# Layer 1's q, k and v projections as sums of three products of rounded high and low parts, stacks of four heads, and a new stage order

## The diff under test

- Layer 1's x is split: `xh1` is the rounded copy of the transposed x (ScalarE), `xl1` the rest (VectorE). `Wq`, `Wk` and `Wv` of layer 1 are split in the same way once, ahead of the loop. Each projection adds high x high, low x high and high x low.
- The four v stages are now (half of the nodes) x (two kinds of edge), 512 columns each, in place of (all nodes) x (one kind).
- The stacks of layer 1 hold four heads, not eight: the second four are written over the first four once their scores are computed. The columns of `Wq`, `Wk`, `bq`, `bk` of layer 1 are permuted on the host so that a stack's first half holds the heads of the first four units.
- `x` is loaded straight into `xb`, `zf0` shares the buffer of `oT0`, and the new weights' inputs are staged in `A1`.
- The stages stand in a new order.

```diff
 ORDER_TEXT = """
-S0.7/1 Z1/3 load_xT/0 v1.0/2 T0.6/1 T0.7/1 load_adj/0 W1/3 load_xTf/1 m1/2 S1.0/2 r1/3 A0.1/1 v1.1/2 o0/1 h1/2
-O0/1 v1.2/2 S1.1/2 v1.3/2 v0/0 N0/1 X1/3 T1.0/2 S1.2/2 S1.3/2 b1/2 L0.0/1 T1.1/2 L0.1/1 F0/1 F1.0/3 T1.2/2 k0/0
-Y0/1 F1.1/3 S1.4/2 T1.3/2 m0/0 q0/0 F1.2/3 S1.5/2 S1.6/2 T1.4/2 A1.0.0/2 A1.0.1/2 A1.0.2/2 A1.0.3/2 F1.3/3
-S1.7/2 R0.0/0 T1.5/2 S0.0/0 R0.1/0 F2.0/3 T1.6/2 F2.1/3 T0.0/0 S0.1/0 R0.2/0 h0/0 S0.2/0 F2.2/3 T1.7/2 R0.3/0
-T0.1/0 F2.3/3 load_adjT/1 T0.2/0 x1/1 A1.1.0/2 S0.3/0 R0.4/0 S0.4/0 r2/3 q1/1 R0.5/0 k1/1 T0.3/0 A1.1.1/2
-load_x/0 A1.1.2/2 S0.5/0 R0.6/0 T0.4/0 V1/2 A0.0/0 S0.6/0 Y1/3 e0/0 A1.1.3/2 R0.7/0 T0.5/0
+v1.2/2 T0.7/1 load_xT/0 load_xTf/1 m1/2 v1.3/2 A0.1/1 Z1/3 o0/1 W1/3 load_adj/0 O0/1 b1/2 S1.0/2 S1.1/2 v0/0
+N0/1 r1/3 S1.2/2 S1.3/2 T1.0/2 L0.0/1 L0.1/1 X1/3 F0/1 h1/2 T1.1/2 k0/0 Y0/1 m0/0 F1.0/3 T1.2/2 q0/0 F1.1/3
+S1.4/2 T1.3/2 S1.5/2 F1.2/3 A1.0.0/2 e0/0 A1.0.1/2 S1.6/2 R0.0/0 S0.0/0 T1.4/2 h0/0 A1.0.2/2 A1.0.3/2 F1.3/3
+R0.1/0 S1.7/2 T0.0/0 T1.5/2 load_x/0 F2.0/3 S0.1/0 R0.2/0 T1.6/2 F2.1/3 T0.1/0 S0.2/0 R0.3/0 S0.3/0 F2.2/3
+T1.7/2 R0.4/0 T0.2/0 F2.3/3 T0.3/0 A1.1.0/2 S0.4/0 r2/3 A1.1.1/2 R0.5/0 x1/1 S0.5/0 A1.1.2/2 A1.1.3/2 A0.0/0
+load_adjT/1 T0.4/0 R0.6/0 V1/2 q1/1 S0.6/0 R0.7/0 T0.5/0 S0.7/0 v1.0/1 v1.1/1 k1/1 Y1/3 T0.6/0
 """
...
-        Qs1, Ks1 = (sb(a, [ST, Q, C, N], F32R) for a in ("Qs1", "Ks1"))
+        Qs1, Ks1 = (sb(a, [ST, Q, N], F32R) for a in ("Qs1", "Ks1"))
...
# DMA queue
+            def stack4(parts, dst, done, half):
+                for k in range(Q // 2):
+                    q = Q // 2 * half + k
+                    for b, part in enumerate(parts):
+                        sp.dma_start(dst[DH * b:DH * b + DH, k:Q:2, :].bitcast(F32),
+                                     part[DH * q:DH * q + DH, :, :].bitcast(F32)).then_inc(done[half], 16)
...
             def h1(n):
                 sp.wait_ge(q1_ready, n + 1)
                 sp.wait_ge(k1_ready, n + 1)
-                stack((qh1, ql1, qh1), Qs1, q1_stacked, 1)
-                stack((kh1, kh1, kl1), Ks1, k1_stacked, 1)
+                sp.wait_ge(first1_used, n + 1)
+                stack4((qh1, ql1, qh1), Qs1, q1_stacked, 1)
+                stack4((kh1, kh1, kl1), Ks1, k1_stacked, 1)
...
# ScalarE
+            nc.scalar.copy(wq1h[:, :, :], wq1_in)
+            nc.scalar.copy(wk1h[:, :, :], wk1_in)
+            nc.scalar.copy(wv1h[:, :, :, :], wv1_in).then_inc(w1h_ready, 1)
...
             def x1_(n):
                 act.wait_ge(xT1_psum, n + 1)
-                nc.scalar.copy(xT1[:, :, :], two(T1)).then_inc(xT1_ready, 1)
+                nc.scalar.copy(xh1[:, :, :], two(T1)).then_inc(xh1_ready, 1)
...
# VectorE
+            nc.vector.tensor_tensor(wq1l[:, :, :], wq1_in, wq1h[:, :, :].bitcast(F32), ALU.subtract)
+            nc.vector.tensor_tensor(wk1l[:, :, :], wk1_in, wk1h[:, :, :].bitcast(F32), ALU.subtract)
+            nc.vector.tensor_tensor(wv1l[:, :, :, :], wv1_in, wv1h[:, :, :, :].bitcast(F32), ALU.subtract)\
+                .then_inc(w1l_ready, 1)
...
+            def x1_(n):
+                dve.wait_ge(xh1_ready, n + 1)
+                low(xl1, T1, xh1).then_inc(xl1_ready, 1)
...
             def v1(n, r):
+                t, pair = r % 2, r // 2 * 2
                 dve.wait_ge(v1_psum, n * R + r + 1)
-                nc.vector.tensor_tensor(V1[:, r, :, :], two([O1, T1][r % 2]), bv[:, r, :, :].to_broadcast([P, T, D]),
+                nc.vector.tensor_tensor(V1[:, pair:pair + 2, t, :], two([O1, T1][r % 2]), bv[:, pair:pair + 2, 0, :],
                                         ALU.add).then_inc(v1_ready, 1)
 
             def S1_(n, u):
                 dve.wait_ge(scores1, n * U + u + 1)
+                if u % 4 == 3:
+                    nc.vector.memset(held[:, u:u + 1], 0.0).then_inc([first1_used, second1_used][u // 4], 1)
...
# TensorE
+            def split_mm(out_, highs, lows, first=True, last=True):
+                pairs = [p for (a, b), (al, bl) in zip(highs, lows) for p in ((a, b), (al, b), (a, bl))]
+                for k, (lhsT, rhs) in enumerate(pairs):
+                    done = mm(out_, lhsT, rhs, first and k == 0, last and k == len(pairs) - 1)
+                return done
...
+            def split_channels(bank_, wh, wl):
+                for o in range(2):
+                    cols = slice(P * o, P * o + P)
+                    last = split_mm(two(bank_)[:, o, :], [(wh[:, c, cols], xh1[:, c, :]) for c in range(C)],
+                                    [(wl[:, c, cols], xl1[:, c, :]) for c in range(C)])
+                return last
+
             def q1(n):
-                pe.wait_ge(xT1_ready, n + 1)
+                pe.wait_ge(xl1_ready, n + 1)
                 if later(n):
                     pe.wait_ge(exp1_ready, n * U - 1)
-                channels(S1, wq1, xT1).then_inc(q1_psum, 1)
+                else:
+                    pe.wait_ge(w1l_ready, 1)
+                split_channels(S1, wq1h, wq1l).then_inc(q1_psum, 1)
...
-                nodes([O1, T1][r % 2], [(xT1[:, c, :], wv1[:, r, c, :]) for c in range(C)]).then_inc(v1_psum, 1)
+                t, pair = r % 2, r // 2 * 2
+                tok = slice(P * t, P * t + P)
+                split_mm([O1, T1][r % 2][:, :],
+                         [(xh1[:, c, tok], wv1h[:, c, pair:pair + 2, :].rearrange("p r d -> p (r d)")) for c in range(C)],
+                         [(xl1[:, c, tok], wv1l[:, c, pair:pair + 2, :].rearrange("p r d -> p (r d)")) for c in range(C)])\
+                    .then_inc(v1_psum, 1)
...
# DMA queue
             def load_x(n):
                 if later(n):
-                    sp.wait_ge(xb_ready, n)
-                sp.dma_start(x_in[:, :, :], graph(x_v, n)).then_inc(x_loaded, 16)
+                    sp.wait_ge(x1_ready, n)
+                sp.dma_start(xb[:, :, :], graph(x_v, n)).then_inc(x_loaded, 16)
```

More of the change, by code:

```diff
@@ L97, in graph_layers_kernel @@
         ident = sb("ident", [P, P])
-        identb = sb("identb", [P, P], BF16)
         wq0, wk0, wv0 = (sb(f"w{a}0_sb", [P, C, D]) for a in "qkv")
         wf0 = sb("wf0", [P, 2 * C, D])
-        wq1, wk1, wo1 = (sb(f"w{a}1_sb", [P, C, D]) for a in "qko")
-        wv1 = sb("wv1_sb", [P, R, C, D])
+        wo1 = sb("wo1_sb", [P, C, D])
+        wq1h, wq1l, wk1h, wk1l = (sb(f"w{a}1{b}_sb", [P, C, D], F32R) for a in "qk" for b in "hl")
+        wv1h, wv1l = (sb(f"wv1{b}_sb", [P, C, R, D], F32R) for b in "hl")
         w1 = sb("w1_sb", [P, C, FF])
@@ L116, in graph_layers_kernel @@
         bqs = sb("bqs", [P, C])
-        x_in = sb("x_in", [P, T, D])
         adj_in = sb("adj_in", [P, T, N], I32)
@@ L134, in graph_layers_kernel @@
         h0 = sb("h0", [P, T, D])
-        zf0 = sb("zf0", [P, C, N])
+        zf0 = oT0
         y0 = h0
@@ L139, in graph_layers_kernel @@
         x1b = sb("x1b", [P, T, D])
-        xT1 = sb("xT1", [P, C, N])
+        xh1, xl1 = (sb(a, [P, C, N], F32R) for a in ("xh1", "xl1"))
         M1 = sb("M1", [P, T, R, T * P], BF16)
         qh1, ql1, kh1, kl1 = (sb(a, [P, C, N], F32R) for a in ("qh1", "ql1", "kh1", "kl1"))
-        Qs1, Ks1 = (sb(a, [ST, Q, C, N], F32R) for a in ("Qs1", "Ks1"))
+        Qs1, Ks1 = (sb(a, [ST, Q, N], F32R) for a in ("Qs1", "Ks1"))
         V1 = sb("V1", [P, R, T, D])
@@ L155, in graph_layers_kernel @@
         x2T = at1
+        stage = A1[:, :, :, :, :].rearrange("p r q t n -> p (r q t n)")
+        wv1_in = stage[:, 0:C * R * D].rearrange("p (c r d) -> p c r d", c=C, r=R)
+        wq1_in, wk1_in = (stage[:, (C * R + C * a) * D:(C * R + C * a + C) * D].rearrange("p (c d) -> p c d", c=C)
+                          for a in range(2))
         wf0_in = gT[:, 0:4, :].rearrange("p (c a) n -> p c (a n)", c=C)
@@ L176, in graph_layers_kernel @@
         ident_ready = sem("ident_ready")
-        identb_ready = sem("identb_ready")
         half_ready = sem("half_ready")
@@ L198, in graph_layers_kernel @@
         ffn0_psum, y0_ready, y0g_ready, x1_ready = sem("ffn0_psum"), sem("y0_ready"), sem("y0g_ready"), sem("x1_ready")
-        xT1_psum, xT1_ready, x1b_ready = sem("xT1_psum"), sem("xT1_ready"), sem("x1b_ready")
+        xT1_psum, xh1_ready, xl1_ready, x1b_ready = sem("xT1_psum"), sem("xh1_ready"), sem("xl1_ready"), sem("x1b_ready")
+        w1h_ready, w1l_ready = sem("w1h_ready"), sem("w1l_ready")
         mask_ready = sem("mask_ready")
@@ L207, in graph_layers_kernel @@
         rT1_psum, at1_ready = sem("rT1_psum"), sem("at1_ready")
+        first1_used, second1_used = sem("first1_used"), sem("second1_used")
         wo1_psum, r1_ready, n1_ready, n1g_ready = sem("wo1_psum"), sem("r1_ready"), sem("n1_ready"), sem("n1g_ready")
@@ L219, in graph_layers_kernel @@
                 (wv0[:, :, :], chunks(w["L0_gnn_Wv"])), (wf0_in[:, :, :], chunks(w["L0_gnn_Wffn"])),
-                (wq1[:, :, :], chunks(w["L1_gnn_Wq"])), (wk1[:, :, :], chunks(w["L1_gnn_Wk"])),
+                (wq1_in, chunks(w["L1_gnn_Wq"])), (wk1_in, chunks(w["L1_gnn_Wk"])),
```

(60 more changed lines are left out.)

## The computation

```python
# layer 1, x: [64, 256, 256] from layer 0
q = (x @ Wq + bq)            # 8 heads of 32
k = (x @ Wk + bk)
attn = softmax(q k^T / sqrt(32))
out = 0
for r in range(4):           # four kinds of edge
    v_r = x @ Wv[r] + bv[r]
    out = out + (attn * (adj == r)) @ v_r
x = layernorm(x + out @ Wo + bo, g1, beta1)
x = layernorm(x + gelu(x @ W1 + b1) @ W2 + b2, g2, beta2)
```

## The kernel as it stood

| | |
|---|---|
| time, median of 3 runs | 4084.56 us (4083.68 to 4085.99) |
| profiled execution, its own time | 4088.35 us |
| its span | 4086.2 us |
| TensorE (PE) busy | 3839.6 us, 94% |
| weight loads (PEld) busy | 3071.5 us, 75% |
| VectorE (DVE) busy | 3355.3 us, 82% |
| ScalarE (ACT) busy | 2451.9 us, 60% |
| GpSimd (POOL) busy | 849.7 us, 21% |
| granted TensorE clock, mean | 0.988 |

### Its profile

One profiled execution on the slowest core, in us unless ns is written; L12 is line 12 of the kernel. 1 busy time (PEld: TensorE's weight loads), 2 busy tenths in 40 slices (PEclk: granted clock), 3 DMA queues, 4 the chain that ended last, 5 costly groups with the idle time before them and its releaser, 6 DMA issues. The chain is left out here.

```text
span 4086.2 us, 84900 instructions
## 1 busy us (share of the span) xinstructions
PE 3839.6 (94%) x27912; PEld 3071.5 (75%) x27912; DVE 3355.3 (82%) x7552; ACT 2451.9 (60%) x6403; POOL 849.7 (21%) x776
## 2 busy tenths in 40 slices
PE   4799999999999999999999999999999999999997
PEld 2577777777777777777777777777777777777775
DVE  1688888888888888888888888888888888888884
ACT  2465665665665665665665665665665665665662
POOL 0022122122122122222122122122122122122121
PEclk7899999999999999999999999999999999999999
DMA  3323322322322322322332232232232233233220
GB/s 104 81 67 78 85 69 77 84 70 76 83 72 75 81 75 74 78 79 74 77 80 74 74 83 75 72 82 77 71 82 78 70 82 79 69 82 80 68 68 24
DMA packets 260640, 309.45 MB, mean 76 GB/s; under 512 B 58368, under 2 KB 161792, under 8 KB 260608
## 3 DMA queue, kind: packets, MB, share of 16 engines
q1 hardware_dynamic: 257936, 309.03, 29.4%
q10 hardware_dynamic: 2672, 0.01, 0.0%
HBM read 90.71 MB, written 16.78 MB: 26 GB/s over the span
## 5 line engine op out<-in xcount | busy, mean ns | idle before, releaser
L657 DVE TENSOR_TENSOR A<-T,M 128x2048 f32<-128x2048 f32 x512 | 1170.6, 2286 | 289.7 <-PE O L717 193.1
L780 PE MATMUL T<-ident,P 128*128 128x128 f32 x4096 | 630.7, 277 | 114.5 <-ACT PT L457 76.5
L448 ACT ACTIVATE P<-P 128x256 f32<-128x256 f32 x1024 | 512.7, 503 | 376.0 <-DVE P L603 376.0
L780 PEld LDWEIGHTS T<-ident,P 128*128 128x128 f32 x4096 | 482.4, 142 | 227.5 <-ACT P L448 95.3
L717 PE MATMUL G<-at,w_sb 128*128 128x256 f32 x2048 | 494.4, 384 | 5.4 <-ACT gT L520 4.3
L717 PE MATMUL O<-A,V 128*32 128x256 f32 x8192 | 493.9, 382 | 0.7 <-DVE A L657 0.7
L717 PE MATMUL G<-w_sb,gT 128*128 128x256 f32 x2048 | 483.7, 379 | 0.9 <-ACT gT L520 0.9
L356 POOL TENSOR_TENSOR rs_b<-ve_b,minus_half 128x2 f32<-128x2 f32 x128 | 89.6, 700 | 1877.8 <-DVE ve_b L545 1877.8
L595 DVE CUSTOM_DVE_ANT_0 P<-S,negm 128x256 f32<-128x256 f32 x1024 | 392.6, 421 | 88.3 <-issue 87.6
L717 PE MATMUL S<-Ks,Qs 96*128 96x256 f32 x1536 | 391.8, 337 | 69.3 <-DVE P L595 41.9
L717 PEld LDWEIGHTS G<-at,w_sb 128*128 128x128 f32 x2048 | 385.4, 191 | 84.2 <-issue 25.9
(11 more groups left out here) (99 smaller groups left out, 6321.1 us busy)
## 6 DMA issues: line engine op xcount, KB each, us to landing
Ks<-kh SPq DMA_DIRECT2D x1024, 64.0 KB, 2.0
Qs<-qh SPq DMA_DIRECT2D x1024, 64.0 KB, 2.0
Ks<-kl SPq DMA_DIRECT2D x512, 64.0 KB, 2.0
Qs<-ql SPq DMA_DIRECT2D x512, 64.0 KB, 2.0
xT<-in_xT SPq DMA_DIRECT2D x64, 256.0 KB, 3.3
adj_in<-in_adj SPq DMA_DIRECT2D x64, 256.0 KB, 3.6
x_in<-in_x SPq DMA_DIRECT2D x64, 256.0 KB, 2.9
xTf<-in_xT SPq DMA_DIRECT2D x64, 256.0 KB, 4.4
```

Of the source, the lines that this page charges most:

```text
L448: last = nc.scalar.activation(pb[:, k, 0:N], pb[:, k, 0:N], ACT.Exp, bias=pb[:, k, N:N + 1], scale=-1.0, accum_out=sum0[:, t, h:h + 1])
L657: nc.vector.tensor_tensor(A1[:, :, q:q + 2, t, :], probs, mask, ALU.mult).then_inc(A1_ready, 1)
L780: last = nc.tensor.transpose(bank_[:, at:at + P], probs[:, k, P * j:P * j + P], ident[:, :])
```

## Forecast, written ahead of the run

The prediction took TensorE to bound the kernel: 4084.6 us less 141 us (64 x 2.2 us a graph) plus 5 us for the weights' split gave 3949, and dropped waits made it 3945 us, range 3890 to 4010.

## Timing with the edit

New time over old: 1.0168, so slower.

The changed kernel takes 4150.43 us (median of 5; 4148.65 to 4157.46) against 4084.56 us: a ratio of 1.0168, 95% interval 1.0154 to 1.0181. It is slower by 66 us, about 1.0 us a graph.

A forecast was written before the change was run, and what follows sets the result against it.

The forecast's parts named there:

- The split products cost TensorE 8.3 us a graph or less, where the float32 ones cost 10.4 us: Layer 1's q, k, v projections: split products take 8.3 or 7.7 us, so TensorE gives back 2.1 to 2.7 us a graph.
- The rival that each product pays a visible weight load of 0.19 us: Layer 1's projections: visible 128x128 weight loads make the products take 10.1 us and the kernel 4110 us; slower had chance 0.05.
- All of the saving is on the path, since TensorE hardly waits: TensorE, idle about 2 us a graph: its saving shortens the kernel, taken as 2.2 us a graph, 141 us in all.
- The waits, the stack's reuse among them, grow by 0.2 to 0.4 us a graph: TensorE's waits for the 2.3 us masking and the stack's reuse may grow by 0.2 to 0.4 us a graph.
- VectorE gets 0.69 us a graph of subtraction and nothing else: VectorE gains one subtraction like the existing low parts' 0.69 us, going from 50.5 to 51.3 us a graph, 87% busy.
- The new order drops some of today's waits: Stage order: a new order that also drops some of the present waits could take a few us more off, giving 3945.
- The one-time split of the weights adds some 5 us at the start: Start of the kernel: splitting layer 1's weights once adds some 5 us to the total.

## Looking back

### Why the prediction was wrong

The forecast was 3945 us, and 4150 us was measured. What the forecast said step by step:

- **The split products cost TensorE 8.3 us a graph or less, where the float32 ones cost 10.4 us.** Nearly right. They start every 0.12 us (256 columns) and 0.23 us (512 columns), and with the changes from one kind to the other they take 8.8 us. The rival that each product pays a visible weight load of 0.19 us is refuted by the 0.12 us.
- **All of the saving is on the path, since TensorE hardly waits.** Wrong, and this step carried the sum: it was to give nearly all of the 141 us. The kernel before, with 1.73 us a graph taken off TensorE's v stages and nothing else changed, fell only from 4085.4 to 4047.3 us: 38 of 111 us. A TensorE wait of 1.13 us, for layer 0's exponentials and the copy behind its transposes, grew to 1.57 us right behind a product block that was 0.43 us shorter. The split projections in the old order with stacks of eight heads gave 43 us, of about 64 x 1.6 = 102 us (the low parts of the weights were not kept in that kernel, for the room, and the high parts read instead: other values, the same work). By these numbers, two microseconds of idle time in 61.5 us meant that TensorE and the others were nearly level, not that it alone set the pace.
- **The waits, the stack's reuse among them, grow by 0.2 to 0.4 us a graph.** Wrong by far. With the projections and the old order kept, going from stacks of eight heads to stacks of four took the kernel from 4042.3 to 4159.4 us, 1.8 us a graph; the second four heads' DMAs can only be issued after the fourth unit's scores, the last of the twelve is issued 2.1 us before the fifth unit's scores start, and TensorE waits 1.75 us for it. It hit the path because the scores, six DMAs for q, six for k and their landing now stand in a row.
- **VectorE gets 0.69 us a graph of subtraction and nothing else.** The subtraction is 0.69 us, but VectorE got 149 / 64 = 2.3 us. The new order puts the four masks beside two GpSimd operations, and their mean went from 419 to 851 ns with their code unchanged (1.7 us a graph). This the forecast had not looked for. Its starting point was too low as well: it put VectorE at 50.5 us a graph, and 3355.3 / 64 is 52.4 us, 85% of a pass of 61.5 us; with the subtraction, 53.1 us in the forecast's 59 us are 90%, not 87%. VectorE was nearer to setting the pace than the forecast had it.
- **The new order drops some of today's waits.** It did: the 1.13 us and 0.57 us waits and the wait for the reused stack aren't there. It brought more in their place, for `at`, for `gT`, and for inputs: TensorE's idle time went from about 2 to about 4 us a graph. And behind the wait for `at` the granted clock fell from 1.00 to 0.50 in 12 of 60 passes, an estimated 20 us, which the forecast had no term for.
- **The one-time split of the weights adds some 5 us at the start.** No run shows this term: the first mask operation starts at 131.2 us after the change and at 132.0 us before it.

**The main cause** of the slowdown, measured step by step from the kernel before, is that what buys the split projections their room, the stack of only four heads, costs more than they give. In the old order the projections alone took the kernel from 4085.4 to 4042.3 us, and the reuse of the stack from there to 4159.4 us: 43 us won, 117 us lost. The new order then hides the reuse's wait (TensorE has no idle time ahead of the score products in four graphs after the change), but it puts other waits in its place and ends at 4150.4 us, hardly below. How far the four-head stacks alone hold the kernel back in the new order stays open: no run has that order with stacks of eight heads placed so that they fit it.

Seen inside the changed kernel, half of the 66 us is the collision that the new order makes. With the masks moved to behind the multiplication into `at` the kernel took 4116.3 us, and with GpSimd's two closing operations left out instead it took 4127.2 us, the masks at a mean of 422 and 419 ns. With the code of before run in the new order the masks took 846 ns in the mean, so it is the order that makes the collision. Of the 34 us won by moving the masks, some 20 us are the clock: in the changed kernel 12 passes in which it fell to 0.50 behind the wait for `at` took about 63.7 us instead of 62.03 us, and in neither of the two kernels without that wait did it fall between 190 and 3970 us. The other 13 us are the usual pass, 61.82 us instead of 62.03 us.

The remaining 32 us over the kernel before are not settled by a run. The trace with the masks moved shows TensorE waiting 1.07 us a graph for the load of the transposed x (issued behind k's six stack DMAs and the output's store in the same queue) and 1.05 us for the last activation into `gT`; that these two make up the rest is argued from the trace only.

On the masks, the Trainium skill, "SBUF — State Buffer", section "Who interferes with whom", says that VectorE and GpSimd share a pair of SBUF ports, that a VectorE `tensor_scalar` in a two-port mode takes it, and that whichever starts second waits for the whole instruction. In which mode the masks run, no trace here shows. Their times agree: four masks took 3.23 us beside GpSimd operations of 1.30 and 1.34 us and 1.42 us without them, and the longest single one was 1502 ns, about one mask and most of one GpSimd operation.

### What to carry to other kernels

An engine with 94% busy and little idle time is not proof that its time is on the path: where another engine is at 82% and both take their work in fixed orders, take the saving off the kernel as it is (leave work out) and see how much arrives; here it was a third. When a buffer is halved, write down the row of steps that the reuse makes serial (last reader, each DMA issue, landing, first reader) and compare it with the time that the order leaves between them. After a new order, compare the mean of every line that wasn't edited; one that doubled, like the masks here, points to what now runs beside it. Compare the lengths of single passes too: their mean hides that 12 of 60 were 1.7 us longer, those in which the granted clock fell.

### What the runs showed of the hardware

- A mask operation of VectorE (128x512, int32 to bf16, both in SBUF) takes 419 ns alone and up to 1502 ns while GpSimd works on SBUF; without GpSimd's two closing operations beside it, it never took over 426 ns.
- Issuing one of the stack's 64 KB DMAs takes the DMA queue about 0.6 us; twelve in a row went from 2027.96 to 2035.63 us, 7.7 us, and the last one's landing, 2.0 us, comes on top.
- Products of float32r parts of 128 rows start every 0.12 us at 256 columns and every 0.23 us at 512, at a granted clock of 1.00, with a fresh 128x128 weight load each; their recorded loads of 0.19 us are hidden.
- TensorE's granted clock fell from 1.00 (2.4 GHz) to 0.50 (1.2 GHz) behind a wait of 1.40 us in 12 of 60 passes, though the wait was as long in the others. The group of products behind it took 3.25 to 3.68 us instead of 1.99 us, the pass about 1.7 us more. With that wait gone, the clock stayed at 1.00 from 190 to 3970 us.
